# Column modes of a sample in eight groups between the channel pairs of the next sample

## The diff under test

The column modes of sample n-1 are cut into eight groups of 16 matmuls (one `ki` each), done behind the pairs 1, 3, 5, 7, 9, 11, 13 and 14 of sample n. The last transposes of a sample move behind the first row modes of the next one. The first and the last sample stand outside the loop, which keeps two samples in its body; behind the last sample its column modes follow in one piece. ScalarE's copy of the finished modes moves to the end of the next sample.

```diff
+            COLUMN_TURNS = (1, 3, 5, 7, 9, 11, 13, 14)
+
+            def in_turn(eng, sample):
+                sample(0, 0)
+                if B > 2:
+                    with eng.Fori(0, B // 2 - 1) as i:
+                        sample(i * 2 + 1, 1)
+                        sample(i * 2 + 2, 0)
+                sample(B - 1, 1)
...
-                    with pe.Fori(0, B // 2) as i:
-                        for u in range(PAIRS):
-                            row_modes(i, u)
-                            if u:
-                                transpose(i, u - 1)
-                            if u == GPS + 1:
-                                column_modes(i, 0)
-                        transpose(i, PAIRS - 1)
-                        column_modes(i, 1)
+                    def column_modes(n, s, ki):
+                        if ki == 0:
+                            pe.wait_ge(t_copied, n * GPS + GPS)
+                        for t in range(2 * WB):
+                            k, ri = t // 2, t % 2
+                            m = (ki * 2 + ri) * KB
+                            last = nc.tensor.matmul(
+                                m_ps[s][:, ki * 2 * M2:(ki + 1) * 2 * M2],
+                                zt[:, s, k, m:m + KB, :], basis_w[:, k, ri],
+                                start=(t == 0), stop=(t == 2 * WB - 1))
+                        if ki == KI - 1:
+                            last.then_inc(m_done, 1)
+
+                    def sample(n, s):
+                        for g in range(GPS):
+                            row_modes(n, g)
+                            if g:
+                                transpose(n, g - 1)
+                            elif not isinstance(n, int) or n > 0:
+                                transpose(n - 1, GPS - 1)
+                            if g in COLUMN_TURNS and (not isinstance(n, int) or n > 0):
+                                column_modes(n - 1, 1 - s, COLUMN_TURNS.index(g))
+
+                    in_turn(pe, sample)
+                    transpose(B - 1, GPS - 1)
+                    for ki in range(KI):
+                        column_modes(B - 1, 1, ki)
...
-                    with act.Fori(0, B // 2) as i:
-                        for u in range(PAIRS):
-                            copy_z(i, u)
-                            if u:
-                                copy_t(i, u - 1)
-                            if u == GPS + 2:
-                                copy_m(i, 0)
-                        copy_t(i, PAIRS - 1)
-                        copy_m(i, 1)
+                    def sample(n, s):
+                        for g in range(GPS):
+                            copy_z(n, g)
+                            if g:
+                                copy_t(n, s, g - 1)
+                            elif not isinstance(n, int) or n > 0:
+                                copy_t(n - 1, 1 - s, GPS - 1)
+                        if not isinstance(n, int) or n > 0:
+                            copy_m(n - 1, 1 - s)
+
+                    in_turn(act, sample)
+                    copy_t(B - 1, 1, GPS - 1)
+                    copy_m(B - 1, 1)
```

More of the change, by code:

```diff
@@ L208, in _, with row_modes @@
                     pe.wait_ge(const_in, NCONST)
-                    def row_modes(i, u):
-                        pe.wait_ge(x_in[u % LOADS], i * (16 * PAIRS // LOADS) + 16 * (u // LOADS + 1))
+                    def row_modes(n, g):
+                        pe.wait_ge(x_in[g % LOADS], n * (16 * GPS // LOADS) + 16 * (g // LOADS + 1))
                         for j in range(HB):
@@ L214, in row_modes, with transpose @@
                                 last = nc.tensor.matmul(
-                                    z_ps[u % 2][64 * ch:64 * ch + 64], basis_h[:, j],
-                                    x_pair[:, u % LOADS, ch, j * W:(j + 1) * W],
+                                    z_ps[g % 2][64 * ch:64 * ch + 64], basis_h[:, j],
+                                    x_pair[:, g % LOADS, ch, j * W:(j + 1) * W],
                                     start=(j == 0), stop=(j == HB - 1))
                         last.then_inc(z_done, 1)
[L220 to L223, removed]
+                    def transpose(n, g):
+                        pe.wait_ge(z_copied, n * GPS + g + 1)
+                        if not isinstance(n, int) or n * GPS + g >= 2:
+                            pe.wait_ge(t_copied, n * GPS + g - 1)
@@ L224, in transpose @@
                         for k in range(WB):
-                            last = nc.tensor.transpose(t_ps[u % 2][:, k], z[:, u % 2, k * P:(k + 1) * P],
+                            last = nc.tensor.transpose(t_ps[g % 2][:, k], z[:, g % 2, k * P:(k + 1) * P],
                                                        mat[:, IDENT])
                         last.then_inc(t_done, 1)
[L229 to L240, removed]
@@ L252, in _ @@
+                    in_turn(pe, sample)
+                    transpose(B - 1, GPS - 1)
+                    for ki in range(KI):
+                        column_modes(B - 1, 1, ki)
                 @block.scalar
                 def _(act):
[L254 to L260, removed]
-                        nc.scalar.copy(
-                            zt[:, u // GPS, :, :, 2 * g:2 * g + 2].rearrange("p k m c -> p (k m) c"),
-                            t_ps[u % 2][:].rearrange("p k (c m) -> p k m c", c=2)).then_inc(t_copied, 1)
@@ L265, in copy_m, with copy_z @@
-                    def copy_m(i, s):
-                        act.wait_ge(m_done, i * 2 + s + 1)
-                        nc.scalar.copy(modes_x[:, i * 2 + s], m_ps[s][:])
-                    with act.Fori(0, B // 2) as i:
-                        for u in range(PAIRS):
-                            copy_z(i, u)
-                            if u:
-                                copy_t(i, u - 1)
-                            if u == GPS + 2:
-                                copy_m(i, 0)
-                        copy_t(i, PAIRS - 1)
-                        copy_m(i, 1)
+                    def copy_z(n, g):
+                        act.wait_ge(z_done, n * GPS + g + 1)
+                        nc.scalar.copy(z[:, g % 2], z_ps[g % 2][:]).then_inc(z_copied, 1)
@@ new lines, in copy_t, with copy_m @@
+                    def copy_t(n, s, g):
+                        act.wait_ge(t_done, n * GPS + g + 1)
+                        nc.scalar.copy(
+                            zt[:, s, :, :, 2 * g:2 * g + 2].rearrange("p k m c -> p (k m) c"),
+                            t_ps[g % 2][:].rearrange("p k (c m) -> p k m c", c=2)).then_inc(t_copied, 1)
+                    def copy_m(n, s):
+                        act.wait_ge(m_done, n + 1)
+                        nc.scalar.copy(modes_x[:, n], m_ps[s][:])
```

## The computation

```python
x = x + _L0_conv_ref(_gn(x), coeff_real, coeff_imag, proj)   # rfftn, 32x32 modes mixed over channels, irfftn
x = x + _L1_conv_ref(_gn(x), weight)                         # circular 5x5 convolution of the reflect-padded x
```

## Baseline

| | before |
|---|---|
| median of 3 runs | 4539.13 us (4528.98 to 4559.7) |
| the profiled execution's own time | 4545.43 us |
| its span | 4543.5 us |
| PE busy | 4236.2 us (93%) |
| DVE busy | 4228.5 us (93%) |
| ACT busy | 2128.6 us (47%) |
| row modes (L214), PE | 471.9 us, 2048 matmuls |
| column modes (L236), PE | 137.1 us, 1024 matmuls |
| transposes (L225), PE | 84.0 us, 512 matmuls |
| statistics (L291), DVE | 620.1 us, 1024 instructions |

### One profiled run, no edit

The page is one execution under the profiler, slowest core; times in us unless marked ns, Lnnn a source line. Parts: engine busy times, 40 slices in busy tenths (PEclk is TensorE's granted clock), DMA queues, the critical chain, the costliest instruction groups (busy, mean ns, idle before and its releaser), DMA issues.

```text
span 4543.5 us, 155643 instructions
## 1 busy us (share of the span) xinstructions
PE 4236.2 (93%) x60178; PEld 2157.6 (47%) x60178; DVE 4228.5 (93%) x4126; ACT 2128.6 (47%) x3574; POOL 1110.0 (24%) x638
## 2 busy tenths in 40 slices
PE   7999997379999999999999999999999999999999
PEld 3444444234444444444444444444444445444445
DVE  8897886879999999999999999999999999999998
ACT  1222221255555555555555555555555555555554
POOL 0000100022222232222222222322222222323322
PEclk9998996589999999999999999999999999999999
DMA  9898894246666666666666666665666566666665
GB/s 410 361 396 343 365 397 152 74 108 153 155 147 151 156 152 150 148 158 152 150 150 155 155 147 151 154 157 144 155 153 156 146 151 156 152 160 150 156 158 125
DMA packets 372635, 830.41 MB, mean 183 GB/s; under 512 B 70144, under 2 KB 71424, under 8 KB 339328
## 3 DMA queue, kind: packets, MB, share of 16 engines
q1 hardware_dynamic: 372352, 826.53, 64.5%
HBM read 554.66 MB, written 271.58 MB: 182 GB/s over the span
## 4 chain that ended last, share of the span: by engine, by line
DVE 35%; issue 21%; PE 11%; ACT 4%; POOL 3%; SPq 2%; DVEq 1%; ACTq 1%; DMA 1%; POOLq 0%
DVE e_ring L1399 11%; DVE x_ring L1384 10%; PE acc L1090 9%; DVE y L1426 4%; ACT split L1238 4%; DVE y L1434 3%; POOL point L1050 3%; DVE split L1417 2%; PE area L1105 2%; DVE point L1412 1%; DVE point L1404 1%; SPq L949 1%; DVE y L1440 1%; SPq L966 1%; DVE y_src L1344 1%
## 5 line engine op out<-in xcount | busy, mean ns | idle before, releaser
L1090 PE MATMUL acc<-split,taps 64*64 64x512 f16 x43104 | 2579.3, 377 | 52.7 <-DVE y L1426 30.1
L1090 PEld LDWEIGHTS acc<-split,taps 64*64 64x64 f16 x43104 | 1298.5, 106 | 1247.8 <-issue 272.9
L1238 ACT ACTIVATE split<-point,cur 128x1032 f16<-128x1032 f32 (+1 forms) x872 | 985.8, 1136 | 764.7 <-POOL point L1050 742.1
L1417 DVE SCALAR_TENSOR_TENSOR split<-point,cur,split 128x1032 f16<-128x1032 f32 (+1 forms) x872 | 1109.7, 1277 | 108.3 <-ACT split L1238 106.9
L291 DVE BATCH_NORM_STATS2 bn<-x_pair 128x6 f32<-128x512 f32 x1024 | 620.1, 679 | 96.4 <-DMA x_pair<-x 86.1
L1038 POOL TENSOR_TENSOR point<-x_ring 128x1032 f32<-128x1032 f32 (+1 forms) x176 | 412.5, 2344 | 1056.6 <-DVE e_ring L1399 856.5
L1384 DVE SCALAR_TENSOR_TENSOR x_ring<-area,cur,x_ring 128x1024 f32<-128x1024 f32 x520 | 650.0, 1276 | 7.6 <-PE area L1105 5.3
L1399 DVE SCALAR_TENSOR_TENSOR e_ring<-x_ring 128x2064 f32<-128x2064 f32 (+2 forms) x353 | 634.5, 1798 | 0.0
L1105 PE MATMUL area<-cols,staged 64*128 64x512 f32 x2080 | 551.2, 632 | 72.3 <-issue 39.3
L1090 PE MATMUL acc<-split,center 64*64 64x512 f16 x8256 | 592.7, 379 | 0.0
L1038 POOL TENSOR_TENSOR point<-e_ring 128x1032 f32<-128x1032 f32 (+1 forms) x176 | 411.1, 2336 | 734.2 <-DVE split L1417 734.2
(11 more groups left out here) (144 smaller groups left out, 2340.4 us busy)
## 6 DMA issues: line engine op xcount, KB each, us to landing
x_ring<-x SPq DMA_DIRECT2D x2056, 128.0 KB, 2.6
x_pair<-x SPq DMA_DIRECT2D x128, 2048.0 KB, 14.8
result<-y SPq DMA_DIRECT2D x2048, 128.0 KB, 2.4
coeff_raw<-coeff_re SPq DMA_DIRECT2D x32, 128.0 KB, 2.7
coeff_raw<-coeff_im SPq DMA_DIRECT2D x32, 128.0 KB, 2.9
x_ring<-x SPq DMA_DIRECT2D x48, 64.0 KB, 2.3
modes_store<-modes_y SPq DMA_DIRECT2D x1, 2048.0 KB, 6.3
y_modes<-modes_store SPq DMA_DIRECT2D x8, 256.0 KB, 3.1
```

The lines of the kernel that those rows point to most:

```text
L1090: last = nc.tensor.matmul(bank[2 * C * c:2 * C * (c + 1), s], lhs, split[rows, k, g_part, c, a:a + W], start=first and a == 0 and n == 0, ...
L1238: nc.scalar.activation(half(ch, k, 0), point_of(ch, k), ACT.Copy, scale=cur[:, ch.par, GAIN:GAIN + 1]).then_inc(hi_ready[k], 1)
L1417: nc.vector.scalar_tensor_tensor(half(ch, k, 1), point_of(ch, k), cur[:, ch.par, GAIN:GAIN + 1], half(ch, k, 0), ALU.mult, ALU.subtract).t ...
```

## A guess before measuring

In the first stage DMA was taken as the bound, with PE just above it once groups are spread (81.1 against 79.7 us a sample). Columns ending 52 to 67 us earlier than 742 us led to 4477 us, range 4458 to 4500.

## Timing with the edit

Run time went down by 1.1%.

The changed kernel takes 4486.7 us (median of 4 runs, 4484.75 to 4487.72) against 4537.51 us before (4 runs, 4528.98 to 4559.7): a ratio of 0.989 with a 95% interval of [0.9866, 0.9913], 50.8 us or 1.1% less. The profiled execution took 4486.81 us, its span is 4485.0 us (before: 4545.43 and 4543.5).

The account below looks back on a forecast made before the run.

Parts of the forecast that it names:

- Two turns (a pair with a column group and one without) take 10.14 us, a sample 81.1: First stage, PE: 5.97 us with a column group plus 4.17 without, against 9.96 of DMA; a sample 81.1 against 79.7.
- The last pair was put near 655 us: First stage: seven samples of 81.1 us from about 91.9 us on put the last pair's start near 655 us.
- allowance of a few us: First stage: a few us allowed because the unrolled first and last samples double the code of PE and ACT.
- DMA sets the pace for most of the stage, and PE waits 0.75 us for each pair: First stage before the change: PE starts a pair every 4.98 us, needs 4.17, so has slack; DMA engines are full.
- The DMA share of 0.56 that was read for a block: First stage, stretch with the fourth column block: buffers fill, DMA's share falls to 0.56 at mean granted clock 0.72.
- With the groups spread, PE takes just longer than DMA: First stage after the change: four buffers even out turns; a sample costs PE 81.1 us, just over DMA's 79.7.
- The columns end near 675 us at full clock, near 690 at half: End of first stage: after the last pair's remaining work and last column block, columns end near 675 or 690 us.
- The strongest way to the other side, half clock while pairs and groups alternate: First stage: one sample at half clock costs about 162 us, giving 4560 us; slower by over 1% had chance 0.04.
- Against 742 us that is 52 to 67 us less: First stage: columns ending near 675 to 690 us instead of 742 save 52 to 67 us of the whole kernel.

## Review

### Why the prediction was right in direction and 10 us off in size

**Main cause.** The kernel is faster because the 14.4 us block of column matmuls no longer keeps TensorE from giving back load buffers. With all of the change kept but the eight groups put back into one block the kernel took 4526.65 us, against 4486.7 us with the groups spread: 40 of the 50.8 us. In the traces the first stage ends at 717.22 us with the block and at 681.84 us without, 35.4 us for seven samples; this is the surer figure, as the trace with the block is of the fastest of ten runs (4519.97 us) and has no fall of the clock in the stage. With the block, the DMA share behind it falls to 0.12 for 5 us. With the eight groups in two halves of 7.2 us, behind pairs 1 and 9, it stays at 0.99, and the last sample's column block, one piece in both kernels, starts only 2.85 us later than with eight groups. So in these kernels what counts is whether the pause outlasts the loads that are queued, not how fine the pieces are. When a piece begins, three loads of 4.98 us are queued or under way, at most 14.9 us, and no buffer comes back for the length of the piece and the pair behind it: 14.4 + 4.2 = 18.6 us with the block, 7.2 + 4.2 = 11.4 us with a half. The traces bear this out: the load that was issued at 102.2 us with the block, at 102.8 us with the halves, is followed by the next after 17.2 and 10.1 us. The Trainium skill, page Perfetto Trace Analysis, section Optimization Strategy, says for kernels with several regimes that "performance may be improved by interleaving those regimes"; the trace agrees, with the 35.4 us.

**The stage's 61.8 us, in three parts.** The pair of traces that stood beside each other differ by 743.65 - 681.84 us. Of that 16.3 us lie between two traces of the kernel before: in the first two column blocks ran at half clock (25.14 and 25.30 us for 14.51), in the second none, and its stage ends at 727.36 us. A further 10.1 us (727.36 to 717.22) lie between that second trace and the change with its groups in one block; up to 4.4 of them are short falls of the clock in the second trace, and the remainder may come from the other parts of the rearrangement. The last 35.4 us are the spreading. The 10.1 us rest on one trace each: over all runs the rearrangement without the spreading cannot be told from the kernel before (0.9991, interval 0.9977 to 1.0004).

**Two turns (a pair with a column group and one without) take 10.14 us, a sample 81.1.** Right: two turns took 10.07 us. The last pair was put near 655 us and started at 660.49. The sum had no term for two waits of PE at the loop's end (2.38 and 2.25 us) and for the fall of the clock behind the first, where 16 row matmuls took 5.14 us instead of 3.65; its allowance of a few us was for the doubled code of the first and last samples. Samples without such a wait took 80.6 us.

**DMA sets the pace for most of the stage, and PE waits 0.75 us for each pair.** Half right: before the change PE waited for a load at 60 of the stage's 128 pairs, and behind a column block it ran pair after pair in 4.17 us, without a wait. The DMA share of 0.56 that was read for a block belongs to one at half clock; the stretches of 45 us with a block at full clock have 0.82 to 0.89.

**With the groups spread, PE takes just longer than DMA.** Right: with 14 of the 16 column matmuls of each group left out the kernel took 4473.04 us, 13.7 less, and PE waited for DMA at all 112 pairs of those samples (75.1 us) instead of at three (2.2 us).

**The columns end near 675 us at full clock, near 690 at half.** They ended at 680.9 us, at full clock, so 6 us late. With the groups of the earlier samples in two halves the same last block ran at half clock and took 25.39 us, so this part was rightly left open.

**The strongest way to the other side, half clock while pairs and groups alternate.** It did not come: from 360 to 405 us, where the granted clock had been 0.72, it was 1.00, and no stretch of 85 us between 90 and 600 us of the changed kernel is below 0.98. The one fall there, behind the first wait at the loop's end, cost 1.5 us.

**The step that was off: "Against 742 us that is 52 to 67 us less", taken off the median.** The 742 us belong to one execution of 4545.43 us, which had two blocks at half clock; the time they were taken from was a median of 4539.13 us. From 4545.43 us the 62 us of the sum lead to 4483, near the measured 4486.8; from the median they lead to 4477. So 6.3 us, the distance between the two starting points, was counted as a gain although the median does not hold that loss. The other 3 to 4 us came behind the stage: 61.8 us saved in it, 58.5 us in the span. From the stage's end to the end of the span the kernel before took 3799.9 us (second trace 3799.1), the changed one 3803.2, and 3801.0 to 3801.8 the three variants of it (one block, two halves, thinned groups); what makes these 3 us was not tried and stays open.

### What to carry to other kernels

A long piece of work on the engine that frees the load buffers cost little here while it and the next pair were shorter than the transfers already queued (2.85 us over the stage with pieces of 7.2 us, against 35.4 us with pieces of 14.4); behind a longer one look for the hole in the DMA share, and cut the piece until it fits. Before a stage's time goes into a sum, set the profiled execution beside the median and look for stretches that run at a lower clock: what one execution lost may not be there to be won in the others. Where variants end in the same last block, compare the block's own length before the variants are compared.

### What the hardware showed that was not expected

The granted clock fell while TensorE was busy. In the first trace of the kernel before (length, busy us of PE, PEld, DVE, ACT and POOL, granted clock, DMA share, GB/s):

```profile
345.00:355.00 10.00, 8.85 (x44) 3.17 (x40) 9.63 (x17) 2.63 (x5) 0.30 (x1) 1.00 1.01 420
355.00:361.00 6.00, 5.62 (x38) 5.62 (x38) 5.96 (x11) 0.33 (x1) 4.43 (x9) 0.76 1.01 422
361.00:367.00 6.00, 6.00 (x30) 6.00 (x30) 5.86 (x10) 0.00 (x0) 1.49 (x5) 0.50 1.01 415
...
380.00:385.00 5.00, 5.00 (x15) 1.80 (x16) 0.00 (x0) 1.87 (x2) 0.00 (x0) 0.50 0.01 3
385.00:390.00 5.00, 5.00 (x23) 1.38 (x22) 0.00 (x0) 0.59 (x1) 0.00 (x0) 0.96 0.43 120
```

The column block began at 355.38 us, behind 0.70 us without work; within it the clock went from 2.4 to 1.2 GHz with PE and its weight loads busy without a break (6.00 of 6.00 us), and it came back about 5 us into the row matmuls behind the block. The Trainium skill, page TensorE: Matmul & The Clock Gate, section What's actually happening, gives 1.2 GHz as the level of an idle array; here the array's rows show it busy, and the measurement decides. The same section says that how many matmuls run at the low level at a kernel's start differs between runs of one kernel. Here it differs in mid-kernel too: of the two traces of the kernel before, one has two slow blocks and the other none.

In the first stage, falls in column work were seen only in pieces of 128 matmuls: two of eight in the first trace of the kernel before, none of eight in the second, none of eight with all groups behind one pair, the last block alone with the groups in two halves. The groups of 16 and the pieces of 64 showed none. The stage's other falls were short and came among row matmuls, behind a wait at the loop's end: in the changed kernel from 255 to 260 us, behind 2.38 us without work,

```profile
255.00:260.00 5.00, 2.62 (x8) 0.79 (x8) 4.82 (x9) 1.26 (x3) 3.92 (x6) 0.71 1.00 415
```

with the two halves behind 2.46 us, and in the second trace of the kernel before behind 1.57 to 1.81 us. Not every such wait brought one: behind the 2.25 us of the changed kernel's second loop end the clock stayed at 1.00.

The spread of the times goes with the clock. Of the 19 runs of the kernel before beside these experiments (4523.95 to 4550.93 us), the four above 4540 us have a mean granted clock of 0.970 or 0.971, the eight below 4530 us one of 0.973 to 0.975; the four of the changed kernel lie within 3 us. What makes the clock fall in one block and not in the next, and why the last block fell with the two halves and not in the changed kernel, stays open.
